# Products without use on TensorE in three places ahead of the first group of attention

## The chip, the cores and the metric

The program runs on one core of a Trainium2 chip. A core has four engines that compute (TensorE, VectorE, ScalarE, GpSimd) and SyncE, which here only issues transfers; each follows its own list of instructions, and semaphores order them against each other. The metric is the time of one execution in microseconds on the device, as the median of several runs. Lower is better.

## What is computed

The inputs are 64 sequences of 128 token ids, a boolean mask and a table of distances. Cut to what matters:

```
h  = tok(ids, mask, rel)          # embedding, masked sum over neighbours, x@w1, layernorm, silu, @w2
h += attn(layernorm(h))           # 8 heads of 32, key j < i and odd, or j == i
h += ffn(layernorm(h))            # 16 experts of width 128, the best two for each token
```

In the token stage each token's embedding and the weighted sum of its neighbours' embeddings go through a 128 to 64 linear layer, a layer norm with gamma and beta, a silu and a 64 to 64 linear layer. The attention adds to it, and so does a mixture of experts, `silu(x@w1[e]) * (x@w2[e])` times `w3[e]`, weighted by the two largest gate probabilities.

## The kernel before

Everything is written out by hand: each engine has a block with its instructions in order and explicit waits on semaphores. The 64 sequences are worked in NG = 16 groups of GB = 4. A `body(g)` of TensorE's block does the attention of group g and, between those steps, the token stage of group g + 1 (of g + 2 for `tok_embed`) and the gate of group g - 1. When all groups are through, the token rows lie sorted by expert in a buffer in HBM, a table of tiles is computed, and rounds of tiles go through the experts; GpSimd writes the results back with 144 indirect transfers (`expert_out`, L637), and VectorE adds them up (L2007, L2009).

Ahead of `body(0)` stands a beginning that runs once. It has these steps, in the order of TensorE's block (L911 on):

- `table_weights` (L656) turns the two embedding tables with a transposition (L659) and multiplies them with the first linear layer (`w1_bd`), so that a table of 100 rows replaces that layer for every token. It waits for six small loads (`embed_loaded`) and for `ident`, the identity matrix in fp32 that GpSimd builds (`IDENT_AT`). VectorE then centres the table and cuts it into three bf16 parts (L1485 to L1499), which ends at `TABLE_AT`.
- `tok_weighted(0)` transposes the masked distances of group 0 (L695); `tok_embed(0)` looks the tokens up in the table with one-hot products; `tok_neighbors(0)` multiplies the transposed distances with the neighbour rows `nbr`, which ScalarE copies from PSUM first (L1173).
- `turn_qkv` transposes the attention weights (L668). `tok_z(0)` transposes the normalised tokens (L718), for which VectorE makes `z_tok` (L1592).
- Four products that exist already, `keep_streaming`, each of the bf16 identity with the mask `causal` of 512 columns, then `h_bias(0)` and `tok_w2(0)`; then `turn_qkv_back` (L677), `key_query`, `tok_embed(1)`, two more of these products, `turn_y(0)` (L745), four more, `keys(0, ...)` and `even_qk(0, ...)`.
- `values(0, 0)` multiplies the first sequence's tokens with the value weights. Its bank is free when VectorE has made `qk_prod` (L1630); ahead of that VectorE cuts the attention weights into high and low parts (L1571 to L1573) and prepares the output weights (`out_weights`, L1535 to L1516). After it comes `body(0)`, whose first step is `scores(0, 0)`.

PSUM has eight banks. `ps_scores` are two of them; the score products of `scores` write both, and VectorE reads both when it takes maxima (L1653) and subtracts them (L1669). `turn_qkv_back` uses them once before, and the copies of its result (L1565) are done at `QKV_AT`, for which TensorE waits ahead of `even_qk`. All other matmuls go through the helper `mm` (L647), so most rows of the profile have that line, and the names of the tiles tell them apart. A product of fp32 operands appears as two instructions in the profile; those of `fp32r` and bf16 operands as one.

Of the kernel before, what the change touches and what calls it, by code (L numbers as in the profile page):

```python
# [14 lines left out]
P = 128  # L15
# [9 lines left out]
def lm_tower_kernel(  # L25
# [4 lines left out]
    NB, S = ids.shape  # L30
    D = w2.shape[0]
    H, _, DH = W_Q.shape
    NA = atom_embed.shape[0]
    NE, _, HID = ew1.shape
    NG = NB // GB
    NTOK = NB * S
# [13 lines left out]
    with ExitStack() as ctx:  # L50
        def sb(name, shape, dt=F32):
            return ctx.enter_context(nc.sbuf_tensor(name, shape, dt))

        def sem(name):
            return ctx.enter_context(nc.semaphore(name))

        psum = [ctx.enter_context(nc.psum_tensor(f"bank{i}", [P, 512], F32)) for i in range(4)]
        ps_scores = ctx.enter_context(nc.psum_tensor("ps_scores", [P, 2, 512], F32))
# [7 lines left out]
        ident = sb("ident", [P, P])  # L66
# [167 lines left out]
        pool_const, dve_const, act_const, pe_const = (sem(n) for n in (  # L234
            "pool_const", "dve_const", "act_const", "pe_const"))
# [40 lines left out]
        def wait(eng, s, v):  # L276

            if isinstance(v, int) and v <= 0:
                return
            eng.wait_ge(s, v)  # L280
# [40 lines left out]
        ZEROS_AT, IDENT_AT, TOK_AT, ONES_AT, CAUSAL_AT, PC, PADS_AT = 1, 3, 7, 8, 13, 38, 49  # L321
# [321 lines left out]
        def _(pe):  # L643
            n = 0

            def mm(out, lhsT, rhs, start=True, stop=True):
                return pe.matmul(out, lhsT, rhs, start=start, stop=stop, skip_group_check=True)  # L647


            def keep_streaming(bank, n):  # L650

                for _ in range(n):
                    mm(bank, ident_b[:], causal[:])

            def table_weights():

                pe.wait_ge(embed_loaded, N_EMBED)
                pe.wait_ge(pool_const, IDENT_AT)
                pe.transpose(ps_tok[:, 0:NA], both_embed[:], ident[0:NA, 0:NA]).then_inc(pe_const, 1)  # L659
                pe.wait_ge(dve_const, EMBED_AT)  # L660
                mm(ps_pt[0:NA, 3 * P:4 * P], embed_t[:], w1_bd[:]).then_inc(pe_const, 1)

            def turn_qkv():

                pe.wait_ge(att_loaded, N_ATT)
                for i in range(3):
                    for c in range(2):
                        last = pe.transpose(ps_pt[:, (i * 2 + c) * D:(i * 2 + c + 1) * D],  # L668
                                            qkv_raw[:, i, c * P:(c + 1) * P], ident[0:D, 0:D])
                last.then_inc(pe_const, 1)  # L670
# [20 lines left out]
            def tok_weighted(g):  # L691
                wait(pe, masked, g + 1)
                wait(pe, v_ready[2], g)
                for b in range(GB):
                    last = pe.transpose(ps_g0[:, b * P:(b + 1) * P], weighted[:, b, :], ident[:])  # L695
                last.then_inc(transposed_w, 1)

            def tok_embed(g):

                wait(pe, onehot_ready, g + 1)  # L700
                wait(pe, resid_set, g)
                wait(pe, b_squares, g)
                for b in range(GB):
                    for part in range(3):
                        last = mm(ps_tok[:, b * P:(b + 1) * P], one_hot[:, b, :], table_b[:, part, :],
                                  start=(b == 0 and part == 0))
                last.then_inc(nb_psum, 1)

            def tok_neighbors(g):
                wait(pe, wt_ready, g + 1)  # L710
                wait(pe, nb_ready, g + 1)
                for b in range(GB):
                    last = mm(ps_tok[:, b * P:b * P + D], weighted_t[:, b, :], nbr[:, b, :], start=False)
                last.then_inc(tok_psum, 1)

            def pair_transposes(dst, src):
                for p in range(NP):
                    last = pe.transpose(dst[:, p * P:(p + 1) * P],  # L718
                                        src[:, 2 * p:2 * p + 2, :].rearrange("p b f -> p (b f)"), ident[:])
                return last  # L720

            def tok_z(g):
                wait(pe, z_ready, g + 1)
                pair_transposes(ps_g0, z_tok).then_inc(z_psum, 1)
# [36 lines left out]
            def both_parts(out, part, i, cols, start):  # L761

                for w in (qkv_high, qkv_low):
                    last = mm(out, part.bitcast(F32R), cols(w[:, i, :]).bitcast(F32R), start=(start and w is qkv_high))
                return last

            def even_qk(g, c):

                wait(pe, g_ready[c], g + 1)
                wait(pe, parts_ready, g + 1)  # L770
                for i in range(2):
                    for w in (qkv_high, qkv_low):
                        last = mm(ps_g[c][:, i * 2 * P:(i + 1) * 2 * P],
                                  w[:, i, c * P:(c + 1) * P].bitcast(F32R), parts_t[:, :, 0:HALF].bitcast(F32R),
                                  start=(i == 0 and w is qkv_high))
                last.then_inc(qk_psum[c], 1)

            def values(g, b):

                p, par = b // 2, b % 2  # L780
                if p == 0:
                    wait(pe, prod_ready[par], g + 1)
                else:
                    wait(pe, v_ready[par], g + 1)
                both_parts(ps_g[par][:, 0:2 * P], parts_t[:, b, :], 2, lambda w: w, True).then_inc(v_psum[par], 1)
# [123 lines left out]

            a_banks = [ps_z[:, 0, :], ps_z[:, 1, :], ps_g1, ps_pt]  # L910
            table_weights()  # L911
            tok_weighted(0)
            pe.wait_ge(dve_const, TABLE_AT)
            tok_embed(0)
            tok_neighbors(0)
            turn_qkv()
            tok_z(0)
            pe.wait_ge(pool_const, CAUSAL_AT)
            keep_streaming(ps_scores[:, 0, :], 4)
# [15 lines left out]
            even_qk(0, 0)  # L935
            pe.wait_ge(dve_const, QKV_AT)
            even_qk(0, 1)
            values(0, 0)
            pe.wait_ge(dve_const, WO_AT)

# [1105 lines left out]
```

## Time and profile before

| what | value |
|---|---|
| median of 3 runs | 678.57 us (678.03 to 678.68) |
| the profiled execution's own time | 679.21 us |
| its span, from first to last instruction | 677.4 us |
| TensorE busy | 571.1 us (84%) |
| VectorE, ScalarE, GpSimd busy | 411.4, 353.9, 377.7 us |
| mean granted clock of TensorE | 0.937 |

The span is the time between the first and the last instruction of the profiled execution; 1.8 us of that execution's time lie outside it. A granted clock of 1.00 is full speed (2.4 GHz) and 0.50 half of it (1.2 GHz). Busy times of matmuls are modelled from their starts, so a busy TensorE is not one at its peak; how far apart the starts are tells more. In a row of the time line, "[1.43 <-DVE z_tok L1592]" says that the engine stood idle for 1.43 us ahead of the row and what ended that.

### The profile page before, as it was taken

Reading aid. Unit: us, or ns where it says so; the run is one execution under the profiler, and the core shown is the slowest. Engines: PE = TensorE matmul, PEld = TensorE weight load, DVE = VectorE, ACT = ScalarE, POOL = GpSimd, SP = SyncE. Lnnn points to the kernel's source line nnn. Section 1 sums busy time; section 2 is a strip of 40 time slices with the busy share of each in tenths; the row PEclk is TensorE's granted clock in tenths of the full one; section 3 lists DMA queues with packets and bytes.
Section 4 is the critical chain, followed back from the end, with each engine's and each line's share of the span. In section 5 each row is a group of like instructions: output and inputs, shape, how many; then the busy total and the mean of one; then the engine's idle time right before and its main releaser. Section 6 shows DMA issues by size and latency. Waiting matters only on the chain.

```text
span 677.4 us, 15578 instructions
## 1 busy us (share of the span) xinstructions
PE 571.1 (84%) x3943; PEld 443.8 (66%) x3944; DVE 411.4 (61%) x1133; ACT 353.9 (52%) x851; POOL 377.7 (56%) x484
## 2 busy tenths in 40 slices
PE   3879999999999999999999998887987888889700
PEld 2557877777777777777777776535666676668500
DVE  4665887877877887787787787623433334333205
ACT  1346876786686686686676685303433334332300
POOL 6621244744744754654664545451777777777750
PEclk9969999999999999999999999997999979795955
DMA  3940110210210210220120000022252222220028
GB/s 76 188 77 1 32 47 11 56 45 10 55 47 8 55 49 7 55 51 13 46 59 12 16 25 23 21 54 46 59 178 60 58 60 57 57 49 28 26 74 317
DMA packets 74755, 37.43 MB, mean 55 GB/s; under 512 B 54054, under 2 KB 66726, under 8 KB 74598
## 3 DMA queue, kind: packets, MB, share of 16 engines
q1 hardware_dynamic: 63382, 25.44, 16.8%
q0 software_dynamic: 8704, 9.06, 4.1%
q10 hardware_dynamic: 2640, 2.58, 1.2%
q8 instruction: 14, 0.23, 0.1%
q14 instruction: 15, 0.12, 0.1%
HBM read 22.73 MB, written 14.32 MB: 55 GB/s over the span
## 4 chain that ended last, share of the span: by engine, by line
PE 64%; DVE 16%; issue 9%; ACT 5%; DMA 3%; POOL 2%; DVEq 1%; SPq 0%; ACTq 0%; POOLq 0%
PE bank L647 22%; PE ps_z L647 17%; PE ps_scores L647 10%; PE bank L828 3%; PE bank L1090 3%; PE bank L1062 3%; PE bank L863 2%; PE bank L718 2%; ACT probs_t L1274 2%; DMA ew_high<-expert_out 1%; ACT g_sb L1242 1%; POOL expert_out L637 1%; PE bank L695 1%; DVE parts_t L1625 1%; DVE lg L1757 1%
## 5 line engine op out<-in xcount | busy, mean ns | idle before, releaser
L637 POOL DMA_INDIRECT expert_out<-y_rows,ends x144 | 139.8, 971 | 61.8 <-issue 40.4
L593 POOL DMA_INDIRECT sorted_rows<-rows,slot_u x120 | 120.2, 1002 | 47.5 <-issue 38.1
L457 POOL TENSOR_TENSOR weighted<-rel_sb,adj_f 128x512 f32<-128x512 f32 x16 | 24.1, 1506 | 90.9 <-PE bank L695 90.7
L647 PE MATMUL ps_z<-v_odd,probs_t 128*128 128x66 f32 x496 | 60.8, 275 | 0.0
L647 PEld LDWEIGHTS ps_z<-v_odd,probs_t 128*128 128x128 f32 x496 | 58.7, 191 | 0.6
L1274 ACT ACTIVATE probs_t<-bank 128x512 f32<-128x512 f32 x64 | 38.1, 597 | 30.2 <-PE bank L828 28.1
L1436 ACT ACTIVATE x_t<-bank 128x512 fp32r<-128x512 f32 x36 | 21.5, 597 | 59.3 <-PE bank L1062 59.3
L1257 ACT ACTIVATE v_odd<-bank 64x128 f32<-64x128 f32 x128 | 35.2, 275 | 26.3 <-PE bank L647 25.1
L647 PE MATMUL bank<-ew_sb,probs 128*128 x288 | 45.4, 307 | 1.3 <-ACT probs L1442 0.9
L1653 DVE TENSOR_REDUCE row_max<-ps_scores 128x16 f32<-128x1024 f32 x32 | 39.0, 1218 | 12.0 <-PE ps_scores L647 12.0
L1957 DVE TENSOR_TENSOR g_sb<-probs_t,ps_scores 128x512 f32<-128x512 f32 x18 | 12.4, 688 | 54.9 <-ACT probs_t L1449 54.9
L647 PEld LDWEIGHTS bank<-ew_sb,probs 128*128 128x128 f32 x288 | 40.7, 217 | 5.4 <-issue 2.8
L472 POOL TENSOR_SCALAR one_hot<-ids_sb,atom_no 100x512 bf16<-100x512 int32 x16 | 26.4, 1650 | 31.7 <-PE bank L647 21.3
L1957 DVE TENSOR_TENSOR g_sb<-probs_t,ps_z 128x512 f32<-128x512 f32 x18 | 12.4, 688 | 49.5 <-ACT probs_t L1449 49.5
L647 PE MATMUL ps_scores<-ew_high,x_t 128*128 x72 | 29.2, 405 | 14.5 <-issue 8.9
L1669 DVE TENSOR_TENSOR probs<-ps_scores,row_max 128x1024 f32<-128x1024 f32 x32 | 38.9, 1215 | 2.8 <-DVE row_max L1661 2.7
L828 PE MATMUL bank<-ident,probs 128*128 128x128 f32 x256 | 39.8, 278 | 0.6 <-ACT probs_t L1274 0.5
L647 PE MATMUL ps_z<-wo_sb,zt 128*128 128x128 f32 x248 | 37.8, 288 | 0.0
L647 PE MATMUL ps_scores<-g_sb,y_t 64*128 64x256 f32 x256 | 37.6, 413 | 0.0
L1242 ACT ACTIVATE g_sb<-bank 128x512 f32<-128x512 f32 x32 | 17.4, 595 | 36.4 <-PE bank L647 36.4
L1265 ACT ACTIVATE probs<-probs 128x1024 f32<-128x1024 f32 x32 | 33.8, 1057 | 4.1 <-DVE probs L1669 3.7
L828 PEld LDWEIGHTS bank<-ident,probs 128*128 128x128 f32 x256 | 29.0, 142 | 10.2 <-issue 7.0
(274 smaller groups left out, 1497.8 us busy)
## 6 DMA issues: line engine op xcount, KB each, us to landing
pads<-sorted_rows SPq DMA_DIRECT2D x142, 33.0 KB
rel_sb<-_fside_BSS_rel_dist_dram SPq DMA_DIRECT2D x32, 128.0 KB
ids_sb<-in_x_dram SPq DMA_DIRECT2D x16, 200.0 KB
expert_out<-y_rows,ends POOLq DMA_INDIRECT x144, 2.2
ew<-in_L_ffn_w_dram SPq DMA_DIRECT2D x4, 512.0 KB, 9.9
out_dram<-resid SPq DMA_DIRECT2D x32, 64.0 KB
resid<-out_dram ACTq DMA_DIRECT2D x1, 2048.0 KB
sorted_rows<-rows,slot_u POOLq DMA_INDIRECT x120
```

Of the source, the lines that this page charges most:

```text
L472: pool.tensor_scalar(one_hot[:].rearrange("p b (two t) -> p b two t", two=2), ids_sb[:].rearrange("p b (t two) -> p b two t", two=2), atom ...
L593: pool.indirect_dma_start(sorted_rows, bass.IndirectOffsetOnAxis(ap=at[:, k, b:b + 1], axis=0), src[:, k, b, :], None).then_inc(rows_sent, 16)
L637: pool.indirect_dma_start(expert_out, bass.IndirectOffsetOnAxis(ap=ends[:, q, u, 1:2].bitcast(U32), axis=0), y_rows[:, q, u, :], None).the ...
L647: return pe.matmul(out, lhsT, rhs, start=start, stop=stop, skip_group_check=True)
L828: last = pe.transpose(bank[:, j * P:(j + 1) * P], probs[:, p, c, at:at + P], ident[:])
L1242: act.activation(g_sb[:, 2 * i:2 * i + 2, :, :].rearrange("p r b k -> p (r b k)"), ps_g[i][:], ACT.Copy).then_inc(g_ready[i], 1)
L1257: act.activation(v_odd[i * HALF:(i + 1) * HALF, b, :, i, 0:DH], odd[:, :, i, :], ACT.Copy)
L1265: act.activation(q, q, ACT.Exp).then_inc(p_ready[p], 1)
L1274: act.activation(probs_t[:, b % 2, :, :].rearrange("p j t -> p (j t)"), probs_bank(g, b)[:], ACT.Copy)\
L1653: dve.tensor_reduce(row_max[:, p, :], s, AXX, ALU.max).then_inc(max_step[p], 1)
L1669: dve.tensor_tensor(probs[:, p, :, :].rearrange("p c (h k) -> p (c h) k", h=H), s, bc(row_max[:, p, :], HALF), ALU.subtract).then_inc(sub_ ...
L1957: dve.tensor_tensor(hidden[:, q % 2, :, :], silu[:, q % 2, :, :], h2, ALU.mult).then_inc(hid_ready[q % 2], 1)
```

## The change

Two helpers are concerned. The new `keep_multiplying(bank, n)` issues n products of the fp32 identity with itself, 128 columns, into the first 128 columns of a bank; the existing `keep_streaming(bank, n)` issues n bf16 products of 512 columns. Nobody reads what they write; all of the new ones write the second bank of `ps_scores`. The wait for the identity in `table_weights` now stands ahead of that for the loads, with nine fp32 products between the two. Ten fp32 products are spread over the token stage (3, 3, 1 and 3), and nine bf16 products stand between `even_qk(0, 1)` and `values(0, 0)`. No wait is added, nothing is removed, and no other engine's instructions change.

```diff
+            def keep_multiplying(bank, n):
+
+                for _ in range(n):
+                    mm(bank[:, 0:P], ident[:], ident[:])
+
             def table_weights():
 
+                pe.wait_ge(pool_const, IDENT_AT)
+                keep_multiplying(ps_scores[:, 1, :], 9)
                 pe.wait_ge(embed_loaded, N_EMBED)
-                pe.wait_ge(pool_const, IDENT_AT)
...
             table_weights()
+            keep_multiplying(ps_scores[:, 1, :], 3)
             tok_weighted(0)
+            keep_multiplying(ps_scores[:, 1, :], 3)
             pe.wait_ge(dve_const, TABLE_AT)
             tok_embed(0)
+            keep_multiplying(ps_scores[:, 1, :], 1)
             tok_neighbors(0)
             turn_qkv()
+            keep_multiplying(ps_scores[:, 1, :], 3)
             tok_z(0)
...
             even_qk(0, 1)
+            keep_streaming(ps_scores[:, 1, :], 9)
             values(0, 0)
```

## Rows read from the trace of the kernel before

**Rows 1.** Section 4 of the page: the chain that ended last, by engine.

```profile
PE 64%; DVE 16%; issue 9%; ACT 5%; DMA 3%; POOL 2%; DVEq 1%; SPq 0%; ACTq 0%; POOLq 0%
```

**Rows 2.** Windows: stretch, length, busy us (instructions) by engine, granted clock, DMA.

```profile
core 0: us, PE busy (x) PEld busy (x) DVE busy (x) ACT busy (x) POOL busy (x), PEclk, DMA share, GB/s
38.00:39.00 1.00, 1.00 (x9) 0.69 (x8) 0.00 (x0) 0.70 (x3) 0.00 (x0) 0.90 0.59 144
39.00:49.00 10.00, 9.20 (x39) 6.64 (x36) 5.62 (x11) 4.45 (x12) 4.30 (x4) 0.50 0.17 41
49.00:50.00 1.00, 1.00 (x8) 0.82 (x8) 1.00 (x1) 0.39 (x1) 0.00 (x0) 0.98 0.58 160
60.00:80.00 20.00, 19.18 (x141) 15.07 (x140) 13.74 (x32) 15.37 (x40) 2.15 (x2) 1.00 0.10 27
```

**Rows 3.** Time line of PE, bf16 products of 512 columns: start, us, what, count.

```profile
18.90 1.91 PE L647 MATMUL ps_scores<-causal,ident_b 128*128 128x512 bf16 x4
...
29.45 1.91 PE L647 MATMUL bank<-causal,ident_b 128*128 128x512 bf16 x4
...
37.58 0.61 PE L647 MATMUL ps_scores<-causal,ident_b 128*128 128x512 bf16 x2
```

**Rows 4.** Time line of PE, the pauses of the beginning.

```profile
6.93 0.43 PE L659 MATMUL bank<-ident,both_embed 100*128 100x100 f32 x1 [6.93 <-DMA w_bd<-in_L_tok_w_dram]
7.86 0.75 PE L647 MATMUL bank<-w_bd,embed_t 128*100 128x128 f32 x2 [0.50 <-DVE embed_t L1485]
9.76 1.12 PE L695 MATMUL bank<-ident,weighted 128*128 128x128 f32 x4 [1.15 <-POOL weighted L465]
12.19 1.46 PE L647 MATMUL bank<-table_b,one_hot 100*128 100x128 bf16 x12 [1.32 <-DVE table_b L1499]
14.22 1.94 PE L647 MATMUL bank<-nbr,weighted_t 128*128 128x64 f32 x8 [0.56 <-ACT nbr L1173]
16.09 0.90 PE L668 MATMUL bank<-ident,qkv_raw 64*128 64x64 f32 x6
18.42 0.69 PE L718 MATMUL bank<-ident,z_tok 128*128 128x128 f32 x2 [1.43 <-DVE z_tok L1592]
...
34.60 0.28 PE L647 MATMUL bank<-parts_t,qkv_low 128*128 128x256 f32 x1
37.23 0.39 PE L647 MATMUL bank<-qkv_high,parts_t 128*128 128x256 f32 x1 [2.35 <-DVE qk_prod L1630]
```

**Rows 5.** Time line of PE, fp32 products and transpositions, at either clock.

```profile
21.29 2.08 PE L647 MATMUL bank<-w_bd,hs 128*128 128x256 f32 x4
23.96 1.54 PE L677 MATMUL ps_scores<-ident,qkv_t 128*128 128x128 f32 x6 [0.60 <-DVE qkv_t L1555]
...
57.85 0.66 PE L647 MATMUL ps_z<-wo_sb,zt 128*128 128x128 f32 x4
```

**Rows 6.** The chain that ended last, in order of time: start, us, what.

```profile
16.92 0.43 DVE ss_a L1587
...
28.81 0.87 PE bank L745 x4
...
31.59 0.57 DVE qkv_u L1571
...
36.76 0.44 DVE qk_prod L1630
```

**Rows 7.** Time line of POOL and DVE: the identity, and the key parts ahead of L745.

```profile
2.10 0.29 POOL L482 TENSOR_SCALAR_AFFINE_SELECT ident<-ident 128x128 f32<-128x128 f32 x1 [0.24 <-POOL ident L481]
...
24.96 1.60 DVE L1615 TENSOR_TENSOR y_tok<-resid,rs_b 128x504 f32<-128x504 f32 x1 [0.60 <-ACT rs_b L1211]
...
27.85 0.48 DVE L1580 TENSOR_TENSOR a_low<-bank,a_high 128x128 fp32r<-128x128 f32 x2
```

**Rows 8.** Time line of PE, the same steps in `body(0)` and in `body(1)`.

```profile
45.84 1.06 PE L647 MATMUL ps_scores<-causal,ident_b 128*128 128x512 bf16 x2
...
48.84 0.73 PE L828 MATMUL bank<-ident,probs 128*128 128x128 f32 x4
...
65.11 0.61 PE L647 MATMUL ps_scores<-causal,ident_b 128*128 128x512 bf16 x2
...
68.81 0.22 PE L647 MATMUL ps_z<-bo_rows,ones_row 65*128 65x128 bf16 x1
...
70.00 1.10 PE L647 MATMUL bank<-nbr,weighted_t 128*128 128x64 f32 x8
70.95 0.59 PE L647 MATMUL ps_scores<-causal,ident_b 128*128 128x512 bf16 x2
...
72.54 0.66 PE L828 MATMUL bank<-ident,probs 128*128 128x128 f32 x4
```

**Rows 9.** The scatters of the expert stage on POOL, and a window at its beginning.

```profile
L637 POOL DMA_INDIRECT expert_out<-y_rows,ends x144: 953/958/1198, 470.3 to 653.8; - x144
...
460.00:470.00 10.00, 9.79 (x47) 7.11 (x48) 2.72 (x8) 4.09 (x6) 0.00 (x0) 0.73 0.19 36
```

## The prediction

> **What bounds the kernel now.** I read the page's chain by engine first: TensorE carries 64% of it and VectorE 16% [rows 1]. The change touches only TensorE, and only the first 38 us, so the second view is the windows with their granted clock. From 39 to 49 us the clock stands at 0.50, which is 1.2 GHz, while the engine is busy for 9.20 of 10.00 us; it fell near 38.8 us (0.90 over the slice 38 to 39) and was full again at 49.04 (0.98 over 49 to 50). A group later, from 60 to 80 us, it is 1.00 [rows 2]. Ahead of the fall TensorE had stood idle for 2.35 us, until VectorE released `values(0, 0)` at 37.23 [rows 4]. That idle stretch is where the nine bf16 products go.
>
> The third view is the time line, because the column of the granted clock reads 1.00 from the start, and the durations say otherwise. Four bf16 products of 512 columns take 1.91 us at 18.90 and again at 29.45, two take 0.61 at 37.58 [rows 3]. Taking the last one's tail of about 0.2 us off, that is 0.43 us each and then 0.21. So TensorE ran at 1.2 GHz up to some 31 us, at 2.4 until 38.8, at 1.2 until 49.04. Matmul time in the first and third stretch can halve, but only where TensorE is what the rest waits for.
>
> The fourth view, the chain in order of time, says where that is. From 16.92 back to the tables and from 31.59 to 37.2 the chain is on VectorE, which works without a gap [rows 6]: a faster TensorE gains nothing there. Between lie the transposition L718, `turn_qkv_back` and what follows it up to `turn_y` (L745) [rows 4 to 6].
>
> **The change part by part.**
>
> *What one product costs.* An fp32 product of 128 columns is two instructions. At 2.4 GHz four such instructions take 0.66 us, with a tail of about 0.2 us, so 0.11 each and 0.22 a product. At 1.2 GHz four of 256 columns take 2.08 us, about 0.46 each; half of that is 0.21 to 0.23, so 0.43 a product [rows 5]. From above, a lone pair of this shape took 0.75 us [rows 4]; from below, 0.22. I take 0.43 in the beginning. A bf16 product is 0.43 or 0.21 [rows 3].
>
> *Nine fp32 ahead of the tables.* The identity is written at 2.39 us [rows 7]; nine products end at 2.45 + 9 × 0.43 = 6.3, and the loads release the transposition at 6.93 [rows 4]. Slack 0.6 us; cost 0. What queues behind them on TensorE is that transposition, and VectorE's whole chain waits for it with no slack, so an overrun here counts in full. At 0.75 a product they would end at 9.2: +2.3 us.
>
> *Three, three, one and three.* The pauses are 1.15, 1.32, 0.56 and 1.43 us, and there is the time in which the tail of the row before drains [rows 4]. Three products at 1.2 GHz are 1.28 us. After the pair: 8.61 + 1.28 = 9.89, less a tail of 0.2, against 9.76. After L695: 10.88 + 1.28 = 12.16 against 12.19. The single one: 13.65 + 0.43 = 14.08 against 14.22. After L668: 16.99 + 1.28 = 18.27 against 18.42. So each fits within 0.1 us. What is behind: `tok_neighbors`, whose end at 16.16 plus ScalarE's square of 0.38 us has to be there when VectorE is free at 16.92, a slack of 0.3 us. Cost 0, at most 0.2.
>
> *Nine bf16 ahead of the values.* At 2.4 GHz they run from about 34.8 to 34.8 + 9 × 0.215 = 36.7, against the release at 37.23 [rows 4]: slack 0.5, cost 0. TensorE's idle time there drops from 2.35 us to some 0.4.
>
> *The gain in `body(0)`.* If the clock doesn't fall at 38.8, the stretch from `scores(0, 0)` at 37.58 to the first transposition of probabilities at 48.84 runs as it does in `body(1)`. From first to second score products it takes 8.26 us now (37.58 to 45.84) and 5.84 in `body(1)` (65.11 to 70.95), where `project_out`, which `body(0)` doesn't have, fills 1.19 us (68.81 to 70.00) [rows 3, 8]. TensorE alone would so need 4.65, but VectorE's maximum, own key and subtraction must come between, some 1.2 + 0.4 + 1.2 us behind the first scores plus hand-overs; I take 5.0, a gain of 3.3 (2.4 to 3.6 by the ends). From second scores to the transposition it is 3.00 now and 1.59 in `body(1)`: 1.4 more. Together 4.7 us, between 3.8 and 5.0. What is late next is TensorE itself: GpSimd's mask for the next group and its transfers have over ten microseconds.
>
> *Does it reach the end?* Every group after that is paced by its own engines, so it all starts earlier. In the expert stage GpSimd issues 144 scatters from 470.3 to 653.8, 1.27 us apart [rows 9]; this pace doesn't depend on TensorE, and only the time of the first one counts, which depends on the attention's end. Around the first tiles the clock is 0.73 on average over 460 to 470 us [rows 9], after a pause of TensorE. How long it stays low may change when the pause moves: up to 1.4 us either way, half of a low stretch of some 3 us more or less. I take 0.
>
> *The gain in the token stage.* The 19 fp32 products keep TensorE at work from 2.45 to 18.3 us with small gaps. If the clock rose before 24 us and stayed, L718 would save 0.25 us, `turn_qkv_back` 0.7, `key_query` 0.5. `turn_y` waits for VectorE's `a_low`, which stands behind `y_tok` (24.96 + 1.60 = 26.56) and takes 0.9: its release would come at about 27.3 instead of 28.3, and the PE queue in front of it (`tok_embed(1)` and two bf16 products, which end at 28.81 now) would be through by then. L745 would start at about 27.2 instead of 28.81 and end 0.3 sooner [rows 5 to 7]. With L718 that is 1.8 to 2.1 us. If it rose at 7 us, another 0.3 from the pair in front of the tables. From below: nothing.
>
> Whether it rises is what the trace doesn't settle. TensorE was at work almost without a pause from 23.96 us on and the durations first halve at about 32; from 39 to 49 it was busy for 9.20 us and stayed low [rows 2]. Being busy in the modelled sense is thus no promise of a rise, and a clock that rises at 12 us may fall again in the pauses behind, since each product then fills half as much of one. I take 0 as the likeliest.
>
> The Trainium skill, page "TensorE: Matmul & The Clock Gate", Part 1, says that the gate judges activity on a clock of its own that doesn't restart with the kernel, so that the same kernel can warm up at different points in different runs. By it the sum would be anything between no gain and the full 7 us from run to run. The three runs shown lie within 0.65 us, which speaks against it here.
>
> *The sum.* −4.7 for `body(0)`, 0 for the rest: 679.21 − 4.7 = 674.5 for a profiled execution. That one is 0.64 us above the median of the runs shown, so 673.9 for the median.
>
> **The rivals.**
>
> *Both stretches gain.* The clock rises in the token stage, stays, and doesn't fall at 38.8. Then 4.7 + 2.0 = 6.7 us: 671.9. For it: the products fill nearly all pauses. Against it: the busy stretches at 1.2 GHz above.
>
> *The fall is only put off, or comes all the same.* The remaining pause of 0.4 us and the small steps at the start of `body(0)` let the clock fall a few microseconds later. Then half of the 4.7 is left: 676.3, or nothing: 678.6. Against it: `body(1)` has the same steps and held 1.00 [rows 2].
>
> *Slower: the nine bf16 products meet a low clock.* If the rise that now comes at 32 us is lost because the work before it has shifted, the nine take 3.85 us and stand in front of `values(0, 0)`, `even_qk` 0.9 longer: 34.9 + 0.9 + 3.85 = 39.6 against 37.23, so +2.4, and with `body(0)` as slow as now 681.0. It decides as soon as the clock is low at 34.9 us and less than half of the stretch 39 to 49 is healed. Against it: nothing between 19 and 34 us is changed unless the clock has risen sooner.
>
> *The gain comes and goes.* By the first rule of the page above, runs of the same kernel would spread over several microseconds. From rows: a rise 3 us sooner or later is worth about 1.5 us in `body(0)`. The median would lie between, at some 675.
>
> **How the numbers follow.** Forecast, `body(0)` alone: 0.46. Both: 0.24. Half or no gain: 0.17 (of it 0.06 for none). Spread between runs: 0.05. Slower by low clock or overrun in front: 0.08. The predicted time is 673.9. Its own range is 672.5 to 675.3, from 3.8 to 5.0 with 1 us for the clock at the experts. For 8 in 10 the range goes from 670.8, the second case with a little more at the experts, to 677.0, which takes in the half gain. A measurement tells 0.2% (1.4 us) from no change. Faster: 0.46 + 0.24, 0.11 of the third case and 0.03 of the fourth, 0.84. Same: 0.06 of the third and 0.02 of the fourth, 0.08. Slower: 0.08.
>
> **What would show it.** Right: in the profile after, the granted clock is 1.00 from 39 to 49 us less what the beginning gains; the idle time ahead of `values(0, 0)` is under 0.6 us; from first to second score products of `body(0)` it takes about 5.0 us instead of 8.26; the last scatter starts 4.7 us earlier. The nine fp32 products end ahead of 6.9 us and L659 starts at 6.93 as before. For the second case: the four bf16 products near 18.9 take 1.1 us instead of 1.91, and L745 starts before 27.5. Wrong: a slice at 0.50 between 36 and 50 us, L659 later than 7.0, or bf16 products ahead of the values that are 0.43 us apart.

## The result and the profile after

| | before | after |
|---|---|---|
| median of 5 runs each | 678.56 us (677.94 to 678.68) | 675.09 us (674.92 to 677.70) |
| the profiled execution | 679.21 us, span 677.4 | 677.70 us, span 675.9 |
| granted clock, mean | 0.937 | 0.919 |

The ratio is 0.995 with a 95% interval of 0.993 to 0.997: 3.5 us faster. The profiled execution of after is the longest of its five. The other four lie between 674.92 and 675.36 us, with clocks of 0.931 to 0.937. Its trace therefore shows where the gain comes from and also what can take part of it back. The profiled executions alone are 1.5 us apart, and the medians 3.5.

The page of after, its row of the clock (tenths of full speed in 40 slices) and its chain by engine. Against [rows 1] the chain keeps its form.

```profile
PEclk9599999999999999999999998997969689787955
...
PE 64%; DVE 16%; issue 9%; ACT 5%; DMA 3%; POOL 2%; DVEq 1%; SPq 0%; POOLq 0%; ACTq 0%
```

The windows of after (columns as in [rows 2]: stretch, length, busy us by engine, granted clock, DMA). From 37 to 50 us the clock is 1.00, where it was 0.50 for ten microseconds. The row of the page has a new 5 in its second slice, for the stretch from 17 to 30 us. That isn't a loss against before: there TensorE ran at half clock up to some 31 us as well, by its durations [rows 3], and the column just has no record of it. One stretch at 0.50 is new at 413 to 416 us.

```profile
17.00:30.00 13.00, 10.84 (x52) 6.98 (x55) 8.12 (x24) 4.71 (x15) 10.37 (x26) 0.50 1.14 189
...
37.00:50.00 13.00, 11.72 (x81) 8.68 (x83) 9.14 (x20) 9.71 (x24) 4.29 (x4) 1.00 0.28 74
413.00:416.00 3.00, 2.82 (x10) 1.32 (x10) 1.44 (x6) 1.55 (x4) 2.36 (x3) 0.50 0.33 78
460.00:470.00 10.00, 8.87 (x44) 6.22 (x43) 3.51 (x9) 3.59 (x6) 2.25 (x3) 0.80 0.20 39
```

The time line of TensorE in after: start, duration, what, count, and in brackets the idle time ahead with what ended it.

```profile
2.45 4.21 PE L647 MATMUL ps_scores<-ident 128*128 128x128 f32 x18 [2.45 <-POOL ident L482]
6.97 0.31 PE L665 MATMUL bank<-ident,both_embed 100*128 100x100 f32 x1 [0.32 <-DMA w_bd<-in_L_tok_w_dram]
...
8.08 0.83 PE L647 MATMUL ps_scores<-ident 128*128 128x128 f32 x6
...
18.05 0.69 PE L724 MATMUL bank<-ident,z_tok 128*128 128x128 f32 x2 [1.16 <-DVE z_tok L1603]
...
34.38 2.12 PE L647 MATMUL ps_scores<-causal,ident_b 128*128 128x512 bf16 x9
36.90 0.39 PE L647 MATMUL bank<-qkv_high,parts_t 128*128 128x256 f32 x1 [0.40 <-DVE qk_prod L1641]
37.24 0.61 PE L647 MATMUL ps_scores<-causal,ident_b 128*128 128x512 bf16 x2
...
42.14 1.10 PE L647 MATMUL bank<-nbr,weighted_t 128*128 128x64 f32 x8 [1.03 <-ACT weighted_t L1191]
43.30 0.38 PE L647 MATMUL ps_scores<-causal,ident_b 128*128 128x512 bf16 x1
...
44.67 0.66 PE L834 MATMUL bank<-ident,probs 128*128 128x128 f32 x4
...
413.18 1.03 PE L647 MATMUL ps_scores<-causal,ident_b 128*128 128x512 bf16 x2 [1.65 <-DVE probs L1680]
...
416.15 0.44 PE L724 MATMUL bank<-ident,y 128*128 128x128 f32 x2
```

Read it against [rows 4]. The loads still release the transposition of the tables (6.93, now 6.97). The idle time ahead of the first values is 0.40 us instead of 2.35. The first transposition of probabilities starts at 44.67 instead of 48.84 [rows 8]: 4.17 us, of which 0.33 were there at the first values. The row of the second scores at 43.30 holds one product of a step that has two, so one record is missing; with it 0.22 us earlier, as in e1 below, the way from first to second scores is 5.84 us instead of 8.26 (2.42 less) and from there to the transposition 1.59 instead of 3.00 (1.41 less).

How the 4.17 us go on, in the two profiled executions: at the second scores of the last group 4.19 are there (417.37, now 413.18); behind the stretch at 0.50 it is 3.64 at L724 (419.79, now 416.15); at the first scatter 3.1, at the last 1.1.

The scatters of after, then the wait of theirs that grew. Before, the wait was 21.4 us in 12 times, and the scatters ran from 470.3 to 653.8 [rows 9].

```profile
L637 POOL DMA_INDIRECT expert_out<-y_rows,ends x144: 953/958/1131, 467.1 to 652.7; - x144
...
  DVE y_rows L1988: 25.7, 18
```

### The profile page after: what moved, and what is told of

Same layout as the page of the kernel before. It is cut to its first block, busy times and chain, and to the rows that moved or that the text cites. A ratio compares the mean times of both kernels' runs of the same rounds, so it can differ in the third digit from the quotient of the medians.

```text
span 675.9 us, 15647 instructions
## 1 busy us (share of the span) xinstructions
PE 575.7 (85%) x3966; PEld 453.3 (67%) x3991; DVE 409.8 (61%) x1133; ACT 354.7 (52%) x851; POOL 377.0 (56%) x484
## 4 chain that ended last, share of the span: by engine, by line
PE 64%; DVE 16%; issue 9%; ACT 5%; DMA 3%; POOL 2%; DVEq 1%; SPq 0%; POOLq 0%; ACTq 0%
PE bank L647 22%; PE ps_z L647 17%; PE ps_scores L647 10%; PE bank L1101 3%; PE bank L1073 3%; PE bank L834 3%; PE bank L869 2%; PE bank L724 2%; ACT probs_t L1285 2%; ACT g_sb L1253 1%; DMA ew_high<-expert_out 1%; PE bank L701 1%; DVE parts_t L1636 1%; DVE lg L1768 1%; DVE p_diag L1688 1%
## 5 line engine op out<-in xcount | busy, mean ns | idle before, releaser
L457 POOL TENSOR_TENSOR weighted<-rel_sb,adj_f 128x512 f32<-128x512 f32 x16 | 24.1, 1509 | 90.2 <-PE bank L701 89.9
L647 PE MATMUL bank<-ew_sb,probs 128*128 x288 | 48.1, 322 | 1.9 <-ACT probs L1453 1.3
L647 PEld LDWEIGHTS bank<-ew_sb,probs 128*128 128x128 f32 x288 | 44.1, 234 | 5.4 <-issue 3.1
L472 POOL TENSOR_SCALAR one_hot<-ids_sb,atom_no 100x512 bf16<-100x512 int32 x16 | 26.3, 1643 | 28.5 <-PE bank L647 17.2
```

Of the source, the lines that this page charges most:

```text
L472: pool.tensor_scalar(one_hot[:].rearrange("p b (two t) -> p b two t", two=2), ids_sb[:].rearrange("p b (t two) -> p b two t", two=2), atom ...
```

## The experiments

Each group of runs has its own executions of the kernel before, on the same chip; ratios are to those. Their medians are 679.71 us (676.36 to 682.00, 31 executions) for e1 to e4, 679.36 (676.47 to 681.70, 23) for e5 to e8, and 679.01 (677.73 to 680.93, 11) for e9 to e12. That is a spread of up to 5.6 us where the first three runs had shown 0.65. So only what is well above a microsecond can be told from medians of 6 to 12 executions, and the traces have to say the rest.

**e1_nine_bf16: the nine bf16 products alone**, on the kernel before.

```diff
             even_qk(0, 1)
+            keep_streaming(ps_scores[:, 1, :], 9)
             values(0, 0)
```

> The kernel before with only the nine bf16 products ahead of the first values. Theory A (these nine alone keep the clock up in body(0), and the fp32 products give only the 0.33 us of the pair in front of the tables): no low stretch between 39 and 49 us, L828 starts near 45.0 instead of 48.84, time 3.2 to 4.0 us under the kernel before, some 675.0. Theory B (the nine need the earlier rise that the fp32 products bring): the clock is low again somewhere between 36 and 50 us and the time is within 1.5 us of the kernel before.

676.20 us (674.07 to 678.68, 10 executions), ratio 0.9954 (0.9932 to 0.9977). Its time line of TensorE:

```profile
34.71 2.12 PE L647 MATMUL ps_scores<-causal,ident_b 128*128 128x512 bf16 x9
...
37.57 0.60 PE L647 MATMUL ps_scores<-causal,ident_b 128*128 128x512 bf16 x2
...
43.41 0.59 PE L647 MATMUL ps_scores<-causal,ident_b 128*128 128x512 bf16 x2
...
45.00 0.66 PE L828 MATMUL bank<-ident,probs 128*128 128x128 f32 x4
```

The values start where they did, the transposition is 3.84 us earlier, the granted clock is 1.00 over all of `body(0)`, and the median gains 3.5 us. The nine bf16 products carry the change.

**e2_fp32_only: after without those nine.**

```diff
             even_qk(0, 1)
-            keep_streaming(ps_scores[:, 1, :], 9)
             values(0, 0)
```

> The changed kernel without the nine bf16 products, so only the 19 fp32 ones. Theory A: the clock rises near 6.5 us, falls near 16.6, rises near 30 and falls again near 38.8, as it did before; values(0, 0) starts at 36.90, and the time is 0.3 us under the kernel before, 678.2. Theory B: the rise at 30.3 instead of 32 is enough to carry the clock through the pause of 2.35 us; then the time is 675.

679.06 us (676.84 to 680.75, 12), ratio 0.9985 (0.9969 to 1.0002): no difference that can be told. Its time line:

```profile
35.83 0.58 PE L647 MATMUL bank<-qkv_high,parts_t 128*128 128x256 f32 x1 [1.70 <-DVE qk_prod L1640]
...
47.48 1.11 PE L834 MATMUL bank<-ident,probs 128*128 128x128 f32 x4
```

Neither theory had the clock right. Here the token stage did gain 1.4 us at the first values, but the clock had fallen ahead of them: it stood at 0.50 from 32.5 to 39.3 us and, behind the next pause, from 42.7 to 49.6. So the transposition started 1.36 us earlier than before and no more.

**e3_after_again: the changed kernel a second time**, without an edit, beside e1 and e2.

> The changed kernel once more, beside the others on one chip. Theory A: 675.1 in most executions; one profiled execution may differ by 2 to 3 us, by where the low stretches of the expert stage fall. Where its trace is of the short kind, the granted clock is full from 412 to 417 us. Rival: the execution of 677.7 was one of a second kind that returns in a fixed share of executions.

675.48 us (674.20 to 679.58, 10), ratio 0.9949 (0.9926 to 0.9972). The changed kernel is 0.7 us under e1 by the medians and 0.3 by the means (676.04 and 676.37), both within the spread: what the 19 fp32 products add is not resolved. In its profiled execution (674.20 us) there is no stretch at 0.50 near 413 us, and the scatters run from 465.5 to 648.9, 183.4 us apart as before (183.5).

**e4_pauses_filled: the token stage's pauses filled for full clock.** After, with more products wherever the clock was now full and the old counts left gaps: fp32 products 3 to 5, 3 to 7, 1 to 2, five new ones ahead of `turn_qkv` and 3 to 9; bf16 products 4 to 8, six new ones behind `tok_w2(0)`, 2 to 7 and 4 to 8.

```diff
-            keep_multiplying(ps_scores[:, 1, :], 3)
+            keep_multiplying(ps_scores[:, 1, :], 5)
...
-            keep_streaming(ps_scores[:, 0, :], 4)
+            keep_streaming(ps_scores[:, 0, :], 8)
...
```

> The changed kernel with the pauses of the token stage filled for full clock: fp32 products 5, 7, 2, 5 (new, ahead of L674) and 9 instead of 3, 3, 1, 0 and 3; bf16 products 8 instead of 4, 6 new ahead of L683, 7 instead of 2 and 8 instead of 4. Theory A (the clock fell at 16.6 us because each product took half its time once it was up, and the pauses were left open): the clock is 1.00 from 7 us through 50, L751 starts near 27.2 instead of 28.26, values(0, 0) near 35.2, and the time is 1.5 to 1.8 us under the changed kernel, 673.4. Rival (the clock falls whatever is put there, or the products overrun their pauses): values(0, 0) at 36.9 or later, time 675 or more.

676.49 us (671.74 to 679.85, 12), ratio 0.9946 (0.9923 to 0.9970). Windows and time line of its profiled execution:

```profile
7.00:40.00 33.00, 29.31 (x217) 21.15 (x217) 24.36 (x78) 13.29 (x35) 20.05 (x49) 1.00 0.83 138
41.00:44.00 3.00, 3.00 (x12) 1.39 (x11) 1.18 (x3) 0.98 (x4) 2.92 (x3) 0.50 0.00 0
```

```profile
34.70 0.39 PE L647 MATMUL bank<-qkv_high,parts_t 128*128 128x256 f32 x1 [0.40 <-DVE qk_prod L1643]
...
39.95 1.31 PE L647 MATMUL bank<-nbr,weighted_t 128*128 128x64 f32 x8 [1.03 <-ACT weighted_t L1193]
...
44.05 0.67 PE L834 MATMUL bank<-ident,probs 128*128 128x128 f32 x4
```

With the clock full from 7 us on the first values come 2.2 us earlier than in after (34.70 against 36.90). But the clock falls after all, behind the pause of 1.03 us in which TensorE waits for ScalarE's `weighted_t`, and the transposition is only 0.62 us ahead of after's. The median isn't under that of the changed kernel (675.48 in e3), where 1.5 to 1.8 us were expected; the intervals can't tell the two apart.

**e5_late_pauses: the pause of the last group and the one ahead of the experts filled**, on after.

```diff
             project_out(g - 1, 1)
+            wait(pe, resid_set, NG)
+            wait(pe, b_squares, NG)
+            keep_streaming(ps_tok[:], 7)
             scores(g, 1)
...
-            keep_streaming(ps_z[:, 0, :], 50)
+            keep_streaming(ps_z[:, 0, :], 63)
```

> The changed kernel with two later pauses of TensorE filled: seven bf16 products of 512 columns ahead of the second scores of the last group (a pause of 1.65 us), and 63 instead of 50 ahead of the first expert tiles (a pause of 3.1 to 3.7 us). Theory C (part of the gain is given back after body(0), in low stretches near 413 us and from 457 on that come by where these pauses meet the clock gate): both stretches at 0.50 are gone, the time from the first transposition of probabilities to the first scatter falls from 421.2 to 422.9 us in the traces so far to 419 to 420.5, and the time is 1 to 2 us under the changed kernel. Rival (the expert stage is paced by the scatters alone and the first one waits for transfers): the same time as the changed kernel within 0.5 us.

674.20 us (672.08 to 675.35, 6), ratio 0.9927 (0.9908 to 0.9947). Its windows:

```profile
405.00:420.00 15.00, 13.89 (x100) 10.54 (x99) 10.60 (x32) 9.94 (x27) 8.19 (x11) 1.00 0.11 29
455.00:470.00 15.00, 12.99 (x77) 8.95 (x77) 5.36 (x16) 6.06 (x9) 3.83 (x4) 1.00 0.22 43
```

Both late stretches at half clock are gone (0.50 and 0.80 in after). From the first transposition (44.83) to the first scatter (464.6) it takes 419.8 us, against 422.5 in after (44.67 to 467.1) and 421.2 in e3: that much the traces show. Of the ratios, 0.9927 is 1.4 us under the 0.9947 or so of the changed kernel. The intervals overlap a little, so a gain in the time is likely and not shown.

**e6_front_doubled: 18 fp32 products ahead of the tables instead of nine**, on after, to see what an overrun costs.

```diff
-                keep_multiplying(ps_scores[:, 1, :], 9)
+                keep_multiplying(ps_scores[:, 1, :], 18)
                 pe.wait_ge(embed_loaded, N_EMBED)
```

> The changed kernel with 18 instead of nine fp32 products ahead of the tables. Theory (an overrun there counts in full, since VectorE's chain waits for L665): at full clock after about 6.5 us the second nine end near 8.6 us, L665 starts at 8.6 to 8.7 instead of 6.95, and the time is 1.6 us over the changed kernel; if the clock stays low in front, L665 starts at 10.3 and it is 3.3 us over. Rival (the chain has slack later, at the loads or at GpSimd's constants): under 0.8 us over.

676.94 us (673.02 to 682.44, 12), ratio 0.9966 (0.9942 to 0.9991). First TensorE's, then VectorE's time line:

```profile
2.44 6.72 PE L647 MATMUL ps_scores<-ident 128*128 128x128 f32 x36 [2.44 <-POOL ident L482]
9.00 0.25 PE L665 MATMUL bank<-ident,both_embed 100*128 100x100 f32 x1
18.98 0.44 PE L724 MATMUL bank<-ident,z_tok 128*128 128x128 f32 x2 [1.50 <-DVE z_tok L1603]
```

```profile
11.48 0.29 DVE L1504 TENSOR_TENSOR table<-table,table_mean 100x128 f32<-100x128 f32 x1
...
13.00 0.56 DVE L1510 CAST table_b<-table 100x128 bf16<-100x128 f32 x1
...
14.74 0.52 DVE L1539 TENSOR_SCALAR w_bd<-w_bd,w_mean 64x64 f32<-64x64 f32 x2
```

The same two VectorE steps in after, and L1506:

```profile
9.38 0.80 DVE L1504 TENSOR_TENSOR table<-table,table_mean 100x128 f32<-100x128 f32 x1
...
10.48 0.29 DVE L1506 TENSOR_TENSOR table_r<-table,table_b 100x128 f32<-100x128 f32 x1
...
13.24 0.92 DVE L1539 TENSOR_SCALAR w_bd<-w_bd,w_mean 64x64 f32<-64x64 f32 x2
```

By the ratios this is 1.3 us over the changed kernel, which the intervals don't resolve. In the traces the overrun of 2.03 us at the tables is 0.93 us at L724 and 0.53 at the first values (37.43); the clock differed from 16.8 us on (half in after, full in e6 up to 21.2), so the second figure isn't the overrun's alone. VectorE's chain is what shortened: the two steps took 0.51 and 0.40 us less, while another, L1510, took 0.33 more (0.56, and 0.23 in after). What sets these durations is open. GpSimd works through the whole stretch in both runs, and in after L1504 and L1506, which have one shape, took 0.80 and 0.29 us beside the same instruction of GpSimd (L472, 9.31 to 10.94 us).

**e7_nine_at_low_clock: e1 without the ten bf16 products that were there before**, so that the nine meet a clock that has had less to rise on.

```diff
-            keep_streaming(ps_scores[:, 0, :], 4)
...
-            keep_streaming(ps_g0[:], 2)
...
-            keep_streaming(ps_g0[:], 4)
...
+            keep_streaming(ps_scores[:, 1, :], 9)
             values(0, 0)
```

> The kernel before with the nine bf16 products ahead of the first values but without the ten bf16 products that it has before them (4, 2 and 4). So the clock should still be low at 34.9 us. Theory (the nine are free only at full clock): they take 3.8 us, values(0, 0) starts at 38.5 to 39.7 instead of 37.22, the clock is full soon after, and the time is 2 to 5 us over that of the nine alone with the ten in place (e1): 678 to 681. Rival (the clock rises in time without the ten): values(0, 0) at 37.2 and 676.

678.90 us (674.25 to 680.67, 12), ratio 0.9991 (0.9971 to 1.0010). Three executions are at or under 675.3 us, nine at or over 677.1. The profiled one was of the three (675.27): the clock rose just ahead of the nine, they took 2.12 us, and nothing was lost. So this profile doesn't explain the median.

**e11_low_clock_look: a second profiled execution of the same kernel.**

> A second profiled execution of the kernel of e7 (nine bf16 products ahead of the values, none of the ten before them). Nine of twelve executions of e7 took 677.1 us and more, the profiled one 675.3, in which the clock rose at 35.1 us, just ahead of the nine. Theory: in an execution of the slow kind the nine stand 0.43 us apart, end near 39.5, and values(0, 0) starts there instead of at 37.3. Rival: the nine run at full clock here too, and the slow kind has another cause.

680.25 us, like the nine long ones. Its time line:

```profile
35.48 2.35 PE L647 MATMUL ps_scores<-causal,ident_b 128*128 128x512 bf16 x9
37.47 0.47 PE L647 MATMUL bank<-qkv_high,parts_t 128*128 128x256 f32 x1
...
42.80 1.97 PE L647 MATMUL bank<-nbr,weighted_t 128*128 128x64 f32 x8 [1.03 <-ACT weighted_t L1178]
...
47.57 1.11 PE L828 MATMUL bank<-ident,probs 128*128 128x128 f32 x4
```

In this execution too the clock was up for most of the nine, and they cost 0.2 us. What costs is the fall behind the pause of 1.03 us, as in e4 and e2: half clock from 42.7 to 49.6 us. At the first scores of `body(1)` this execution is 3.0 us behind e7's profiled one (64.26 and 61.26), and the other 2.0 of the 4.98 between them come later. The theory that the nine products at low clock are the price isn't borne out here; since neither profile has all nine at low clock, it isn't tested either.

**e8_all_pauses: e4's and e5's edits, the pause in `body(0)` filled, and eight products behind each round of experts.**

```diff
+                if isinstance(g, int) and g == 0:
+                    keep_streaming(ps_z[:, 0, :], 4)
                 if there(g, 1):
...
+                if not last:
+                    keep_streaming(ps_scores[:, 0, :], 8)
                 return experts
```

> The token stage filled for full clock as in e4, four more bf16 products in body(0) ahead of tok_neighbors(1), where the clock of e4 fell, the two later pauses filled as in e5, and eight bf16 products at the end of each round of the expert stage but the last. Theory A and C together: full clock from 7 us to the experts, L834 of body(0) near 42.0, the first scatter near 461, waits of the scatters for VectorE under 22 us, 670 to 671 us, and a smaller spread. Rival (the added products lie in front of work that is released sooner than in the trace): 674 or more.

674.48 us (671.21 to 676.18, 6), ratio 0.9932 (0.9908 to 0.9956). The transposition starts at 42.45 and the first scatter at 463.1, the earliest of all, but the last scatter leaves 186.1 us after the first:

```profile
L637 POOL DMA_INDIRECT expert_out<-y_rows,ends x144: 954/958/1173, 463.1 to 649.2; - x144
```

**e9_no_round_products: e8 without the eight behind each round.**

```diff
-                if not last:
-                    keep_streaming(ps_scores[:, 0, :], 8)
                 return experts
```

> The kernel with all pauses filled (e8) without the eight products at the end of each expert round. Theory D (those products stand in front of rows that VectorE could hand on sooner, so the scatters wait; the first scatter of e8 came at 463.1 us, but the last came 186.1 us after it instead of 183.4): from first to last scatter 183 to 184 us, time 1 to 2 us under e8, 672.5 to 673.5, and 2 to 3 us under the changed kernel on the same chip. Rival (the longer expert stage of e8 is the low stretch from 495 to 509 us and the order of the rounds, not the products): the same as e8, 674.2 to 674.5.

673.13 us (672.00 to 675.57, 6), ratio 0.9917 (0.9898 to 0.9935), the lowest median of all kernels here. Windows, time line and scatters of its profiled execution (672.37 us):

```profile
5.00:50.00 45.00, 40.39 (x288) 29.12 (x288) 31.64 (x92) 20.87 (x52) 24.94 (x54) 1.00 0.70 119
405.00:470.00 65.00, 57.91 (x357) 35.61 (x356) 31.97 (x116) 20.80 (x48) 29.05 (x35) 1.00 0.17 39
```

```profile
35.18 0.39 PE L647 MATMUL bank<-qkv_high,parts_t 128*128 128x256 f32 x1 [0.40 <-DVE qk_prod L1648]
...
39.23 1.03 PE L647 MATMUL ps_z<-causal,ident_b 128*128 128x512 bf16 x4
...
42.96 0.66 PE L834 MATMUL bank<-ident,probs 128*128 128x128 f32 x4
```

```profile
L637 POOL DMA_INDIRECT expert_out<-y_rows,ends x144: 952/958/1113, 463.5 to 647.3; - x144
```

The full clock reaches across `body(0)`, the scatters' wait for VectorE is 20.1 us in 8 times (24.1 in e8), and they span 183.8 us. No gain from the products behind the rounds is seen; that they cost something rests on one profile of each kernel and on intervals that overlap.

**e10_after_same_chip: the changed kernel beside e9.**

> The changed kernel a third time, for a comparison on the chip of e9 and e12: 675 to 676.5 in the median, single executions from 674 to 679.

675.98 us (672.72 to 677.10, 6), ratio 0.9945 (0.9925 to 0.9966). The third measurement of the change agrees with the first two (0.995, 0.9949). In this profiled execution the first values came at 34.95, and the clock fell in the pause of `body(0)`:

```profile
41.00:44.00 3.00, 3.00 (x13) 1.72 (x12) 1.18 (x3) 1.18 (x5) 2.72 (x3) 0.50 0.01 3
```

The transposition started at 44.34: what the beginning had gained, this fall took back.

**e12_bf16_pauses_only: e1 with the four products in `body(0)` and e5's late ones, and no fp32 product.**

```diff
+            keep_streaming(ps_scores[:, 1, :], 9)
             values(0, 0)
...
+                if isinstance(g, int) and g == 0:
+                    keep_streaming(ps_z[:, 0, :], 4)
...
+            wait(pe, resid_set, NG)
+            wait(pe, b_squares, NG)
+            keep_streaming(ps_tok[:], 7)
...
-            keep_streaming(ps_z[:, 0, :], 50)
+            keep_streaming(ps_z[:, 0, :], 63)
```

> The kernel before with bf16 products only: the nine ahead of the values, four in body(0) ahead of tok_neighbors(1), seven in the last group and 63 instead of 50 ahead of the experts; no fp32 product. Theory (the clock in the token stage is worth up to 2.3 us, in body(0) 4, later 1 to 2): 1.5 to 2 us over e9, 674 to 675, and about 1 us under the changed kernel. Rival (the filled token stage brings nothing to the end): the same as e9 within 0.5 us.

673.82 us (672.75 to 674.58, 5), ratio 0.9916 (0.9900 to 0.9932): equal to e9 within the spread. By the medians the filled token stage adds 0.7 us, by the ratios nothing; a microsecond or more either way isn't excluded. Its profiled execution shows by chance what the prediction's slower rival described, nine products that partly meet a low clock:

```profile
25.21 0.84 PE L647 MATMUL bank<-table_b,one_hot 100*128 100x128 bf16 x12
...
33.75 3.08 PE L647 MATMUL ps_scores<-causal,ident_b 128*128 128x512 bf16 x9
```

They take 0.96 us more than 2.12, and the first values follow at 36.48 without a pause. That is still earlier than in e1 (37.22), since in this execution the clock rose near 22 us (the twelve products at 25.21 take 0.84 us, and 1.46 in e1), with no fp32 product in front of it, and fell again at 32.3.

## Why the prediction came out as it did

The forecast was 673.9 us within 670.8 to 677.0; 675.09 was measured. The main mechanism was right: nine products in the pause ahead of the values keep the clock up in `body(0)`. Its size was put too high, and what the prediction said of the rest of the kernel holds only in part. Its sign that the last scatter would start 4.7 us earlier failed: 1.1 us came in the profile. (Its narrower range also has a slip: 3.8 us with 1 us for the clock gives 675.8 as its upper end, and not 675.3.)

- **The nine fp32 ahead of the tables: right.** 18 instructions took 4.21 us and ended at 6.66, which is 0.36 later than forecast and within the slack; L665 started at 6.97. That "an overrun here counts in full" was wrong: of 2.03 us only 0.93 reached L724 and 0.53 the first values (e6). The step took VectorE's durations as fixed, and they aren't; what sets them is open.
- **Three, three, one and three at no cost: right.** L724 starts at 18.05 against 18.42 before, and at 18.42 in e2, where the clock was low up to 12 us and the first of these products took nearly twice as long.
- **Nine bf16 free, idle time some 0.4 us: right.** 2.12 us, ending at 36.5, idle 0.40.
- **The gain in `body(0)`: right in kind, too large in size.** The term "I take 5.0" for first to second scores measured 5.84 in e1 and, with its missing record, in after: the value of `body(1)`, and not below it. The 1.4 us behind the second scores came as forecast (3.00, now 1.59). The prediction took only VectorE's steps between the two. TensorE waits there 1.03 us for ScalarE's `weighted_t`, and that stands in ScalarE's queue behind the copies of the values. ScalarE's time line in after:

```profile
40.51 0.56 ACT L1268 ACTIVATE v_odd<-bank 64x128 f32<-64x128 f32 x2 [0.17 <-PE bank L647]
41.09 0.38 ACT L1270 ACTIVATE v_even<-bank 64x256 f32<-64x256 f32 x1
41.49 0.60 ACT L1191 ACTIVATE weighted_t<-bank 128x512 f32<-128x512 f32 x1
```

  Removing `project_out` from the sum gained nothing, since ScalarE is late either way. The term was 4.7, and 3.8 came in both e1 and after. Where the clock does fall behind this pause, less is gained: in e10 the same stretch took 9.05 us from the first scores to the transposition, against 7.43 in after.
- **The token stage: 0 was right for the time and wrong for the reason.** The clock did not stay low: the added products after the pair of the tables run at 0.11 us an instruction (six in 0.83 at 8.08), so it was full near 7 us. It fell again at 16.8 (0.89 over the slice 16 to 17) and rose at about 30.4 (0.78 over 30 to 31); the prediction had considered it, since at full clock three products fill only half of the pause. The "another 0.3 from the pair" came (0.33). Where the clock rose again before 24 us and held to the values or nearly, the first values came at 34.95 to 35.83 (e2, e5, e10); in e3 it fell once more at 24.0, and they came at 36.55. The fp32 products don't decide it: e12 has none, and its clock rose near 22 us.
- **"The fall is only put off": true of some executions.** `body(0)` was held at full clock in the profiles of after, e1, e3, e6 and e7. It fell behind the pause of 1.03 us in e2, e4, e5, e10 and e11, and in none of the three profiles with four products there (e8, e9, e12). Where nothing fills the pause it fell in five of ten profiles, so three without a fall could also be chance (one in eight). The argument against this rival, that `body(1)` has the same steps and held, missed that `project_out` stands in that pause in `body(1)` and nothing does in `body(0)`.
- **"This pace doesn't depend on TensorE": only roughly.** In after's profiled execution 0.55 us went in the last group (half clock from within a pause of 1.65 us, which before has too and without a fall), 0.5 more up to the first scatter and 2.0 while the scatters ran (185.6 instead of 183.5 us). Over all profiles this span is 182.9 to 186.1 us, and 183.4 in e3, which is the same kernel. So it is mostly spread; that it was 186.1 with products behind each round is one profile, and what sets it is open.
- **The spread between executions: misjudged.** The prediction set three runs within 0.65 us against the Trainium skill's rule (page "TensorE: Matmul & The Clock Gate", Part 1) that the gate doesn't restart with the kernel and warm-up points vary from run to run. With 31 executions the kernel before covers 5.6 us, and identical kernels differ in where the clock rises and falls: after at 16.8 us, e3 at 13.8, e10 at 16.9; `body(0)` at full clock in two of these three and not in e10; the last group full only in e3. The traces agree with this rule. For matmuls without a break the same page of the Trainium skill gives the transition as half a microsecond either way. Here, with pauses between the steps, the clock rose again before 24 us in some profiles and at 30.4 in after, which is far more; the measurement decides. The chance of 0.05 for "comes and goes" was too small, and its 675 us the closest of the numbers.

The sum with measured terms, for the profiled executions: 4.17 less 0.55 in the last group, 0.5 up to the first scatter and 2.0 during the scatters is 1.1 at the last scatter, and the executions are 1.5 us apart. The 3.5 us of the medians lie near the 3.8 of `body(0)`, but part of the executions behind them lose some of that again (e10) and others gain in the token stage (e3, e10). That the forecast came within 1.2 us is so in part luck: a term that was 0.9 too high and losses and gains that it had put at nothing.

What stays open: whether the fp32 products are worth anything at all (e1 and e3 are 0.7 us apart, and so are e12 and e9, which fills the token stage further; both within the spread), how much of e12's gain over e1 is `body(0)` and how much the late pauses, and whether nine products entirely at low clock cost the 2.4 us that the rival gave, of which only 0.96 was seen.

## What to carry to other kernels

Where an engine's clock falls behind a pause, the pause costs twice, once as idle time and once as the slow stretch behind it; look for the last pause ahead of each slow stretch and fill that one, with a count worked out at the clock that the filling itself will bring about. When a step's own time shrinks, ask which other engine's queue delivers the next operand, as ScalarE's did here. And before an effect under 1% is judged, run the kernel before often enough to know its spread: three runs can agree by chance.

## What the runs showed of the hardware

- The granted clock reads 1.00 from the start of every trace, though four bf16 products of 512 columns took 1.91 us [rows 3], and four take 1.03 us at full clock (e9): ahead of the first change on record the column says nothing.
- VectorE's time for one instruction is not constant: L1504 (100x128 in fp32) took 0.80 us in after and 0.29 in e6, where it ran 2.1 us later, and the two of L1539 took 0.92 and 0.52. GpSimd was at work beside them in both runs, and what sets the difference is not shown.
- The same pause at the same place, 1.03 us in after and 1.02 in e10, which are one program, was followed by a fall in e10 and by none in after, with the clock full ahead of it in both.
- Where the clock first rises isn't fixed either: in after, e3, e5 and e10 the first six fp32 instructions behind the pair of the tables took 0.83 us, and in e2, whose beginning is the same, 1.49.
